# First attention layer of a hybrid transformer kernel: where the next step's difference, its three products and its k mix stand in the order of ScalarE and VectorE

## The chip, the cores and the metric

The kernel runs on the 8 cores of one Trainium2 chip. Each core computes one sequence of the batch of 8 (2048 tokens of 1024 features) and the cores exchange nothing. The metric is the device time in microseconds of the slowest core. In the text PE is TensorE, DVE is VectorE, ACT is ScalarE, POOL is GpSimd and SP is SyncE, which issues most transfers.

## The reference

Four blocks, each added to its input: a first attention, a feed-forward block, a second attention, the same feed-forward block again. The change touches only the first attention, which is a recurrence over time:

```python
x_prev = jnp.pad(x, ((0, 0), (1, 0), (0, 0)))[:, :-1]      # x is normalized per token
k = (x * mix_k + x_prev * (1.0 - mix_k)) @ Wk.T
v = (x * mix_v + x_prev * (1.0 - mix_v)) @ Wv.T
r = jax.nn.sigmoid((x * mix_r + x_prev * (1.0 - mix_r)) @ Wr.T)
def step(carry, kv):                 # per token, 16 heads of 64
    sa, sb = carry
    kt, vt = kv
    eu = jnp.exp(u + kt)
    num = sa + eu * vt
    den = sb + jnp.maximum(eu.sum(-1, keepdims=True), 1e-06)
    ek = jnp.exp(kt)
    return (ew * sa + ek * vt, ew * sb + ek.sum(-1, keepdims=True)), num / den
return r * wkv @ Wo.T
```

The feed-forward block (1024 to 4096 to 1024) uses weights that are rounded to -1, 0 and 1 after a division by their mean absolute value, so all of w1 and w2 (32 MB) are read once for the mean and once again to be rounded. The kernel does both beside the first attention.

## The kernel before, in words

**Steps.** The first attention runs in 8 steps, `gg` = 0 to 7, of 256 tokens (two tiles `t` of 128). Each engine has its own program, written out by hand, with semaphores between them; an engine works through its list in order, so a wait stops everything behind it on that engine. Within a step the 1024 features go in four blocks `j` of 256.

**What a step needs, in order of data.** DVE takes the statistics of the two tiles (`norm`), POOL the root, ACT writes the normalized tile `axln` (`norm`, L960). TensorE transposes it (L598) and ACT copies it to `x3` (`x_evac`, L966), which holds the tokens and, in column 0, the last token of the step before. DVE computes `dif`, token minus token before (`difference`, L1232). ACT multiplies it by the mix constants, 8 instructions for each of k, v and r (`product`, L976, into `xk`, `xv`, `xr`), and DVE adds the token before to each (`mix`, L1238, semaphores v_mk, v_mv, v_mr). TensorE then forms the projections k, v and r, four blocks each (`proj`, L608, 16 matmuls a block).

**What follows the projections.** ACT takes the exponential of k (`exp_k`, L984) and the tanh of r (`tanh_r`, L990). TensorE sums the exponentials by head (`head_sums`, L621; it waits for all four), DVE forms the reciprocal of the denominators (`denominators`, L1247 to L1267), TensorE spreads it over the features (`inverse_rows`, L636 and L637). DVE forms the numerators with two scans a block (`numerators`, L1276 to L1289) and multiplies numerator, reciprocal and gate (`gate`, L1297 and L1303, which waits for the tanh). TensorE projects the result (`output`, L653) in the next step, behind that step's head sums, and DVE adds it to the input (`residual`, L1244). ACT's x copies of the next step's tiles wait for the transposes, which stand on TensorE behind those outputs and the first r block.

**Where things stand in a step of TensorE.** k blocks 0 to 3, v block 0, head sums, four output blocks of the step before, r block 0, transposes for the next step, v block 1, inverse rows 0, then r, v and inverse rows in turn. The projections and outputs share five PSUM banks in that order, so a block waits until the fifth block before it has been read: k block 2 for the tanh of r block 2, k block 3 for the numerators of v block 3, v block 0 for the tanh of r block 3.

**The weights beside it.** ACT's `quant(gg, spot)` and DVE's `ternary(gg, spot)` are pieces of the weights' work. In steps 0 to 3 (32 pieces of 1 MB) ACT sums absolute values (L932); spots 4 and 6 hold two pieces. From step 4 on, 64 half pieces (512 KB) are scaled and rounded, 5 of 8 by ACT (L952 and, one spot later, L942), 3 of 8 by DVE (L1197, L1202). SP loads them in one fixed order; each load waits (L284, L294) until its buffer's last reader is done, and the first half piece waits for the last sum (L291).

**The orders that the change edits.** On ACT, in `attn_a_scalar`: exponentials 0 and 1, the r product of the same step, exponentials 2 and 3, quant 0, norms and copies of the next step, quant 1, tanh 0, quant 2 to 4, tanh 1, k product of the next step, quant 5, tanh 2, quant 6, v product, tanh 3, quant 7. On DVE, in `attn_a_vector`: gate 0, numerators 1, ternary 3, difference of the next step, ternary 4, gate 1, ternary 5, numerators 2, ternary 6, k mix of the next step, gate 2.

Of the kernel before, what the change touches and what calls it, by code (L numbers as in the profile page):

```python
# [137 lines left out]
def build(stack):  # L138
# [9 lines left out]
    g = {n: stack.enter_context(nc.sbuf_tensor(n, s, d)) for n, s, d in SB_KEEP}  # L148
# [777 lines left out]
    def attn_a_scalar(e):  # L926
# [43 lines left out]
        def product(gg, m, done, used):  # L970
            e.wait_ge(S["v_dif"], gg + 1)
            if gg:
                e.wait_ge(S[used], 4 * gg)
            xm = (g["xk"], g["xv"], g["xr"])[m]
            for ic in range(NIC):
                i = e.activation(xm[:, 256 * ic:256 * ic + 256], g["dif"][:, 256 * ic:256 * ic + 256], Act.Identity,  # L976
                                 bias=0.0, scale=g["mixc"][:, 8 * m + ic:8 * m + ic + 1])
            i.then_inc(S[done], 1)
# [7 lines left out]
        def tanh_r(gg, j):  # L986
            e.wait_ge(S["p_r"], 4 * gg + j + 1)
            if 4 * gg + j >= 2:
                e.wait_ge(S["v_g"], 4 * gg + j - 1)
            e.activation(th[:, 512 * (j % 2):512 * (j % 2) + 512], a_bank("r", gg, j), Act.Tanh,  # L990
                         scale=0.5).then_inc(S["a_th"], 1)
# [13 lines left out]
        e.activation(decr[:, 0:1], decr[:, 2:3], Act.Exp, scale=-1.0)  # L1005
        e.activation(dec[:, 8:16], dec[:, 8:16], Act.Exp)
        e.activation(decr[:, 1:2], decr[:, 1:2], Act.Exp).then_inc(S["a_dec"], 1)
        for gg in range(8):
            exp_k(gg, 0)
            exp_k(gg, 1)  # L1010
            product(gg, 2, "a_pr", "p_r")
            exp_k(gg, 2)
            exp_k(gg, 3)
            quant(gg, 0)
            if gg < 7:
                norm(2 * gg + 2)
                norm(2 * gg + 3)
                x_evac(2 * gg + 2)
                x_evac(2 * gg + 3)
            quant(gg, 1)  # L1020
            if gg:
                tanh_r(gg, 0)
            if gg == 0:
                tanh_r(gg, 0)
            quant(gg, 2)
            quant(gg, 3)
            quant(gg, 4)
            tanh_r(gg, 1)
            if gg < 7:
                product(gg + 1, 0, "a_pk", "p_k")  # L1030
            quant(gg, 5)
            tanh_r(gg, 2)
            quant(gg, 6)
            if gg < 7:
                product(gg + 1, 1, "a_pv", "p_v")
            tanh_r(gg, 3)
            if gg == 7:
                x_quant(e, 0)
                x_whole(e, 0)
            quant(gg, 7)  # L1040
# [132 lines left out]
    def attn_a_vector(e, step, after):  # L1173
# [54 lines left out]
        def difference(gg):  # L1228
            e.wait_ge(S["a_axt"], 2 * gg + 2)
            if gg:  # L1230
                e.wait_ge(S["a_pr"], gg)
            e.tensor_tensor(out=g["dif"][:].rearrange("p (a q) -> p a q", q=256), in0=x3[:, :, 1:257],  # L1232
                            in1=x3[:, :, 0:256], op=Alu.subtract).then_inc(S["v_dif"], 1)
# [36 lines left out]
        def numerators(gg, j):  # L1270
            q = 4 * gg + j
            o = 512 * (j % 2)
            e.wait_ge(S["p_v"], q + 1)
            if q >= 2:
                e.wait_ge(S["v_g"], q - 1)
            e.tensor_tensor(out=pn[:, o:o + 512], in0=ek[:, 512 * j:512 * j + 512], in1=a_bank("v", gg, j),  # L1276
                            op=Alu.mult).then_inc(S["v_p"], 1)
            e.wait_ge(S["v_p"], q + 1)
            for half in range(2):
                b = 2 * j + half  # L1280
                step(e.tensor_tensor_scan(out=sa[:, 257 * b + 1:257 * b + 257],  # L1281
                                          data0=dec[:, b:b + 1].to_broadcast([128, 256]),
                                          data1=pn[:, o + 256 * half:o + 256 * half + 256],
                                          initial=sa[:, 257 * b:257 * b + 1], op0=Alu.mult, op1=Alu.add))
            after()
            for half in range(2):
                b = 2 * j + half
                pv = pn[:, o + 256 * half:o + 256 * half + 256]
                step(e.scalar_tensor_tensor(out=pv, in0=pv, scalar=dec[:, 8 + b:9 + b],  # L1289
                                            in1=sa[:, 257 * b:257 * b + 256], op0=Alu.mult, op1=Alu.add))  # L1290
# [30 lines left out]
        for gg in range(8):  # L1321
# [21 lines left out]
            if gg:  # L1343
                residual(2 * gg - 2)
                residual(2 * gg - 1)
            ternary(gg, 2)
            if gg:
                gate(gg, 0)
            numerators(gg, 1)
            ternary(gg, 3)  # L1350
            if gg < 7:
                difference(gg + 1)
            if gg == 0:
                gate(gg, 0)
            if gg in (3, 4):
                wscale(gg - 3)
            ternary(gg, 4)
            gate(gg, 1)
            ternary(gg, 5)
            if gg == 7:  # L1360
# [2 lines left out]
                x_stats(e, 0, step, after)  # L1363
            numerators(gg, 2)
            ternary(gg, 6)
            if gg < 7:
                mix(gg + 1, g["xk"], "a_pk", "v_mk")
            else:
                x_center(e, 0, step, after)
            gate(gg, 2)  # L1370
            if gg < 7:
# [302 lines left out]
```

## Time and profile before

| | |
|---|---|
| median of 3 runs | 1691.38 us (1691.23 to 1780.83) |
| the profiled execution's own time | 1692.75 us |
| its span, slowest core (core 2) | 1691.7 us |
| spans of the 8 cores | 1678.9 to 1691.7 us |
| busy on core 2 | PE 1515.7, DVE 1189.5, ACT 950.7, POOL 243.2 us |
| mean granted TensorE clock, core 2 | 0.946 |

The profile is of one execution, on its slowest core; the span runs from its first to its last instruction and lies 1.05 us under the execution's own time. The first attention takes the first 403 us or so of the span. Its steps follow each other at some 45 to 50 us. Times of rows are us from the start of the span.

### The profile page before, as it was taken

What the parts mean: (1) busy time and instruction counts of PE and PEld (TensorE: products, weight loads), DVE (VectorE), ACT (ScalarE), POOL (GpSimd) and SP (SyncE); (2) the same over time, 40 slices, a digit from 0 to 9 for tenths busy, and PEclk for the clock granted to TensorE, in tenths of its full rate; (3) what the DMA queues carried; (4) which work ended last, traced back from release to release, by engine and by line L of the source; (5) the groups of instructions that cost most, each with busy time, mean ns of one, the idle gap of its engine ahead of it and who ended that gap; (6) DMA issues with size and microseconds to landing.
All of it is one profiled execution on the core that took longest, in us unless ns stands there. A gap on an engine that the chain in (4) does not pass through costs nothing.

```text
span 1691.7 us, 27930 instructions; the slowest of 8 cores (1678.9 to 1691.7 us)
## 1 busy us (share of the span) xinstructions
PE 1515.7 (90%) x9268; PEld 826.4 (49%) x9268; DVE 1189.5 (70%) x2119; ACT 950.7 (56%) x1298; POOL 243.2 (14%) x272
## 2 busy tenths in 40 slices
PE   2778878976999999999988899999789999999998
PEld 2555545652344444444446566666334444444443
DVE  3677789888777777777744566655677777777773
ACT  4588878784645464646525444544246464646552
POOL 1010000001122212121101111111121212121210
PEclk9898888876899999999999999999789999999999
DMA  9999597573245555553263655555633433333323
GB/s 173 242 294 312 204 286 208 161 229 107 50 112 102 123 107 120 111 120 87 39 175 71 125 126 126 125 126 126 150 81 70 98 77 92 78 91 80 89 51 87
DMA packets 292574, 221.28 MB, mean 131 GB/s; under 512 B 240448, under 2 KB 240704, under 8 KB 292432
## 3 DMA queue, kind: packets, MB, share of 16 engines
q1 hardware_dynamic: 280208, 190.65, 44.0%
q0 software_dynamic: 12224, 28.84, 8.6%
q8 instruction: 77, 1.26, 0.3%
q14 instruction: 65, 0.53, 0.1%
HBM read 147.09 MB, written 31.46 MB: 106 GB/s over the span
## 4 chain that ended last, share of the span: by engine, by line
PE 65%; DVE 12%; ACT 8%; issue 7%; DMA 6%; SPq 1%; DVEq 0%; POOL 0%; ACTq 0%; POOLq 0%
PE pb L709 23%; PE pb L722 21%; PE pb L763 6%; PE pb L653 2%; PE pb L608 2%; PE pbf L803 2%; PE pb L803 2%; PE pb L787 2%; DMA kf<-kfT 1%; PE pbf L819 1%; PE pb L819 1%; ACT w L932 1%; ACT kfT L1121 1%; ACT xr L976 1%; DVE sa L1281 1%
## 5 line engine op out<-in xcount | busy, mean ns | idle before, releaser
L709 PE MATMUL pb<-w,xqT 128*128 128x512 fp8e4 x2048 | 456.1, 384 | 10.7 <-DVE hbuf L1443 8.1
L722 PE MATMUL pb<-w,hqT 128*128 128x512 fp8e4 x2048 | 450.2, 381 | 3.7 <-DVE xt L1428 3.7
L709 PEld LDWEIGHTS pb<-w,xqT 128*128 128x128 bf16 x2048 | 200.2, 99 | 264.5 <-issue 46.5
L722 PEld LDWEIGHTS pb<-w,hqT 128*128 128x128 bf16 x2048 | 201.0, 98 | 248.0 <-issue 14.5
L1066 ACT ACTIVATE hbuf<-hbuf 128x1024 f32<-128x1024 f32 x128 | 135.1, 1056 | 294.4 <-DVE hbuf L1443 290.4
L1060 ACT ACTIVATE hq<-hq,cst 128x1024 bf16<-128x1024 f16 x128 | 136.5, 1137 | 64.6 <-DVE hq L1476 64.6
L1071 ACT ACTIVATE sqjunk<-hbuf 128x1024 fp8e4<-128x1024 f32 x128 | 135.3, 1057 | 11.7
L1443 DVE SCALAR_TENSOR_TENSOR hbuf<-pb,warena 128x512 f32<-128x512 f32 x128 | 93.7, 747 | 51.4 <-PE pb L709 48.6
L1443 DVE SCALAR_TENSOR_TENSOR hbuf<-pb,fx,b1r 128x512 f32<-128x512 f32 x128 | 93.8, 747 | 50.7 <-PE pb L709 47.9
L763 PE MATMUL pb<-xnT,warena 128*128 128x256 bf16 x1024 | 119.9, 277 | 10.0 <-DMA xnT<-xln 6.4
L763 PEld LDWEIGHTS pb<-xnT,warena 128*128 128x128 bf16 x1024 | 99.6, 99 | 25.5 <-issue 12.8
L608 PE MATMUL pb<-xk,warena 128*128 128x256 bf16 x416 | 59.6, 314 | 33.8 <-DVE xk L1238 33.8
L1450 DVE TENSOR_REDUCE warena<-hbuf 128x1 f32<-128x1024 f32 x64 | 77.6, 1212 | 4.1 <-ACT hbuf L1066 2.1
L1450 DVE TENSOR_REDUCE fx<-hbuf 128x1 f32<-128x1024 f32 x64 | 77.6, 1212 | 2.8 <-ACT hbuf L1066 0.9
L560 POOL TENSOR_TENSOR xt<-xt,b2r 128x1024 f32<-128x1024 f32 x32 | 74.8, 2339 | 0.0
L1104 ACT ACTIVATE qT<-pb,bqk 128x256 bf16<-128x256 f32 x64 | 26.8, 470 | 84.3 <-PE pb L763 84.3
L608 PEld LDWEIGHTS pb<-xk,warena 128*128 128x128 bf16 x416 | 46.1, 112 | 46.5 <-issue 35.7
L653 PE MATMUL pb<-warena,gT 128*128 128x512 bf16 x200 | 52.1, 420 | 15.8 <-DVE gT L1303 15.8
L608 PE MATMUL pb<-xv,warena 128*128 128x256 bf16 x416 | 53.4, 285 | 12.9 <-DVE xv L1238 6.5
L932 ACT ACTIVATE w<-w 128x2048 f32<-128x2048 f32 x32 | 60.9, 1910 | 5.2 <-DMA w<-w_t 5.2
L1121 ACT ACTIVATE qfT<-pb,cst 128x512 bf16<-128x512 f32 x64 | 38.7, 687 | 35.4 <-PE pb L787 35.4
L608 PE MATMUL pb<-xr,warena 128*128 128x256 bf16 x416 | 56.5, 296 | 0.0
(229 smaller groups left out, 2201.6 us busy)
## 6 DMA issues: line engine op xcount, KB each, us to landing
w<-w_t SPq DMA_DIRECT2D x32, 1024.0 KB, 19.8
xt<-r_hbm SPq DMA_DIRECT2D x53, 512.0 KB, 4.6
w<-w_t SPq DMA_DIRECT2D x30, 512.0 KB, 9.4
stage<-w_t SPq DMA_DIRECT2D x28, 512.0 KB, 8.1
r_hbm<-xt SPq DMA_DIRECT2D x25, 512.0 KB, 3.1
y<-xt SPq DMA_DIRECT2D x16, 512.0 KB, 3.2
r_hbm<-xt POOLq DMA_DIRECT2D x8, 512.0 KB, 8.1
xt<-x POOLq DMA_DIRECT2D x8, 512.0 KB, 10.6
```

Of the source, the lines that this page charges most:

```text
L560: e.tensor_tensor(out=r, in0=r, in1=b2r[:], op=Alu.add).then_inc(S["g_b2"], 1)
L608: i = e.matmul(bank[:, 256 * half:256 * half + 256], W[:, o:o + 128], xm[:, 256 * ic:256 * ic + 256], start=(ic == 0), stop=(ic == NIC - 1))
L653: m = e.matmul(a_bank("o", gg + 1, 2 * i + half), gT[:, 256 * ic + 128 * i:256 * ic + 128 * i + 128], proj_rhs(3, ic, half), start=(ic == ...
L709: m = e.matmul(pb[cb % 4][:], xqT[n % 2][:, 128 * ic:128 * ic + 128], W8[:, 4096 * cb + 512 * ic:4096 * cb + 512 * ic + 512], start=(ic == ...
L722: m = e.matmul(pb[4 + oh][:], hqT[:, 128 * hc:128 * hc + 128], W8[:, o:o + 512], start=(hc == 0), stop=(hc == 31))
L763: m = e.matmul(bk[:, 256 * half:256 * half + 256], W[:, o:o + 128], xnT[:, 256 * ic:256 * ic + 256], start=(ic == 0), stop=(ic == NIC - 1))
L932: e.activation(b, b, Act.Abs, accum_out=g["wacc"][:, i:i + 1]).then_inc(S["a_wq"], 1)
L1060: e.activation(hqb[:, 1024 * j:1024 * j + 1024], hq16[:, 1024 * j:1024 * j + 1024], Act.Identity, bias=cst[:, 1:2], scale=1.0).then_inc(S[ ...
L1066: e.activation(hj, hj, Act.Gelu).then_inc(S["a_gl"], 1)
L1071: e.activation(g["sqjunk"][:], hb[:, 1024 * j:1024 * j + 1024], Act.Square, accum_out=fx[:, o:o + 1], saturate=False).then_inc(S["a_hs"], 1)
L1443: e.scalar_tensor_tensor(out=hb[:, 512 * cb:512 * cb + 512], in0=pb[cb % 4][:], scalar=fx[:, o + 22:o + 23], in1=b1r[:, 512 * cb:512 * cb ...
L1450: step(e.tensor_reduce(out=fx[:, o:o + 1], in_=hb[:, 1024 * j:1024 * j + 1024], axis=AX, op=Alu.max, apply_absolute_value=True))
```

## The change

Nothing is computed differently. On DVE, in steps 1 to 6, the difference of the next step moves from behind ternary 3 to ahead of gate 0, and the k mix of the next step from behind ternary 6 to ahead of gate 1; step 0 keeps its order. On ACT the r product moves from between exponentials 1 and 2 of its own step to behind tanh 3 of the step before (step 0's own: ahead of exponential 0), the k product from behind tanh 1 to behind tanh 0, the v product from behind quant 6 to behind quant 4; tanh 1 moves from behind quant 4 to behind quant 2, and tanh 2 stands ahead of quant 5 instead of behind it. The numerators get a wait for the exponential that they read, since the r mix no longer implies it.

```diff
@@ attn_a_scalar
+        product(0, 2, "a_pr", "p_r")
         for gg in range(8):
             exp_k(gg, 0)
             exp_k(gg, 1)
-            product(gg, 2, "a_pr", "p_r")
             exp_k(gg, 2)
             exp_k(gg, 3)
             quant(gg, 0)
...
             quant(gg, 1)
-            if gg:
-                tanh_r(gg, 0)
-            if gg == 0:
-                tanh_r(gg, 0)
+            tanh_r(gg, 0)
+            if gg < 7:
+                product(gg + 1, 0, "a_pk", "p_k")
             quant(gg, 2)
+            tanh_r(gg, 1)
             quant(gg, 3)
             quant(gg, 4)
-            tanh_r(gg, 1)
-            if gg < 7:
-                product(gg + 1, 0, "a_pk", "p_k")
-            quant(gg, 5)
-            tanh_r(gg, 2)
-            quant(gg, 6)
             if gg < 7:
                 product(gg + 1, 1, "a_pv", "p_v")
+            tanh_r(gg, 2)
+            quant(gg, 5)
+            quant(gg, 6)
             tanh_r(gg, 3)
+            if gg < 7:
+                product(gg + 1, 2, "a_pr", "p_r")
@@ numerators
+            e.wait_ge(S["a_ek"], q + 1)
             e.wait_ge(S["p_v"], q + 1)
@@ attn_a_vector
             ternary(gg, 2)
+            if 0 < gg < 7:
+                difference(gg + 1)
             if gg:
                 gate(gg, 0)
             numerators(gg, 1)
             ternary(gg, 3)
-            if gg < 7:
+            if gg == 0:
                 difference(gg + 1)
-            if gg == 0:
                 gate(gg, 0)
             if gg in (3, 4):
                 wscale(gg - 3)
             ternary(gg, 4)
+            if 0 < gg < 7:
+                mix(gg + 1, g["xk"], "a_pk", "v_mk")
             gate(gg, 1)
...
             numerators(gg, 2)
             ternary(gg, 6)
-            if gg < 7:
+            if gg == 0:
                 mix(gg + 1, g["xk"], "a_pk", "v_mk")
-            else:
+            elif gg == 7:
                 x_center(e, 0, step, after)
             gate(gg, 2)
```

## Rows read from the trace of the kernel before

**Rows 1.** The stretches of steps 3, 4 and 6: length, busy us (instructions), clock, DMA.
```profile
166.00:210.00 44.00, 36.33 (x266) 25.76 (x266) 31.72 (x60) 36.15 (x56) 3.29 (x6) 0.88 0.64 219
...
210.00:258.00 48.00, 35.34 (x248) 24.72 (x249) 40.59 (x69) 39.27 (x60) 3.29 (x6) 0.82 0.93 274
...
305.00:355.00 50.00, 39.34 (x255) 26.39 (x253) 42.82 (x68) 37.56 (x52) 2.71 (x4) 0.75 0.58 186
```

**Rows 2.** ACT in order of time, step 3: start, us, instruction, [idle before <- releaser].
```profile
182.88 1.94 ACT L966 ACTIVATE x<-pb 128x1024 bf16<-128x1024 bf16 x2 [7.85 <-PE pb L598]
184.70 1.91 ACT L932 ACTIVATE w<-w 128x2048 f32<-128x2048 f32 x1
186.59 0.60 ACT L990 ACTIVATE th<-pb 128x512 bf16<-128x512 f32 x1
...
195.12 3.29 ACT L976 ACTIVATE xk<-dif,mixc 128x256 bf16<-128x256 bf16 x8
...
214.16 1.07 ACT L984 ACTIVATE ek<-pb 128x512 bf16<-128x512 f32 x2
```

**Rows 3.** TensorE in order of time, step 3 and the start of step 4.
```profile
200.51 9.20 PE L608 MATMUL pb<-xk,warena 128*128 128x256 bf16 x64 [4.16 <-DVE xk L1238]
...
215.60 0.80 PE L621 MATMUL pb<-ek,headsum 128*16 128x256 bf16 x3 [3.18 <-ACT ek L984]
```

**Rows 4.** DVE in order of time, step 4, about its first gate.
```profile
229.99 0.69 DVE L1297 TENSOR_TENSOR pn<-pn,pb 128x512 f32<-128x512 f32 x1 [1.72 <-PE pb L637]
232.44 0.69 DVE L1303 SCALAR_TENSOR_TENSOR gT<-th,pn 128x512 bf16<-128x512 bf16 x1 [1.76 <-ACT th L990]
```

**Rows 5.** DVE in order of time, step 6, its first and second gate.
```profile
326.27 0.68 DVE L1297 TENSOR_TENSOR pn<-pn,pb 128x512 f32<-128x512 f32 x1
...
339.97 0.69 DVE L1303 SCALAR_TENSOR_TENSOR gT<-th,pn 128x512 bf16<-128x512 bf16 x1 [3.02 <-ACT th L990]
```

**Rows 6.** DVE in order of time, step 7, its first gate.
```profile
374.87 0.69 DVE L1297 TENSOR_TENSOR pn<-pn,pb 128x512 f32<-128x512 f32 x1 [2.02 <-PE pb L637]
```

**Rows 7.** ACT in order of time, the end of step 0.
```profile
68.67 1.91 ACT L932 ACTIVATE w<-w 128x2048 f32<-128x2048 f32 x1 [5.02 <-DMA w<-w_t]
```

**Rows 8.** DVE in order of time, step 1.
```profile
81.82 0.69 DVE L1212 BATCH_NORM_STATS2 ax<-w 128x6 f32<-128x512 f32 x1 [5.46 <-DMA w<-x]
...
97.55 0.67 DVE L1244 TENSOR_TENSOR xt<-pb,xt 128x512 f32<-128x512 f32 x1
...
103.76 1.22 DVE L1232 TENSOR_TENSOR dif<-x 128x2048 bf16<-128x2048 bf16 x1
```

**Rows 9.** ACT in order of time, step 1.
```profile
93.62 1.94 ACT L966 ACTIVATE x<-pb 128x1024 bf16<-128x1024 bf16 x2 [4.22 <-PE pb L598]
```

**Rows 10.** All engines in order of time, step 2.
```profile
124.92 1.07 ACT L984 ACTIVATE ek<-pb 128x512 bf16<-128x512 f32 x2
...
155.88 3.57 PE L608 MATMUL pbf<-xk,warena 128*128 128x256 bf16 x16 [4.40 <-DVE xk L1238]
```

**Rows 11.** DVE in order of time, step 3, its first gate.
```profile
185.56 0.69 DVE L1297 TENSOR_TENSOR pn<-pn,pb 128x512 f32<-128x512 f32 x1 [3.71 <-PE pb L637]
```

**Rows 12.** ACT in order of time, the start of step 4.
```profile
220.18 1.24 ACT L952 ACTIVATE w<-w,cst,fcol 128x1024 f32<-128x1024 f32 x1 [4.94 <-DMA w<-w_t]
```

**Rows 13.** DVE in order of time, step 5, its first gate.
```profile
279.10 0.69 DVE L1297 TENSOR_TENSOR pn<-pn,pb 128x512 f32<-128x512 f32 x1
```

**Rows 14.** ACT in order of time, step 5: first tanh and k product.
```profile
276.32 0.59 ACT L990 ACTIVATE th<-pb 128x512 bf16<-128x512 f32 x1
...
287.16 3.30 ACT L976 ACTIVATE xk<-dif,mixc 128x256 bf16<-128x256 bf16 x8 [0.89 <-DVE dif L1232]
```

**Rows 15.** ACT in order of time, step 6, ahead of its second tanh.
```profile
338.14 1.24 ACT L952 ACTIVATE stage<-stage,cst,fcol 128x1024 f32<-128x1024 f32 x1 [1.88 <-DMA stage<-w_t]
```

**Rows 16.** TensorE in order of time, from the k products of step 7.
```profile
347.26 3.57 PE L608 MATMUL pb<-xk,warena 128*128 128x256 bf16 x16 [9.08 <-DVE xk L1238]
...
360.21 1.21 PE L621 MATMUL pb<-ek,headsum 128*16 128x256 bf16 x8 [0.67 <-ACT ek L984]
```

## The prediction

> **What bounds the kernel now.** I read the times of the cores first, then the chain that ended last, which runs through the first attention layer up to about 403 us of the span and from there on almost wholly through the products of the feed-forward blocks. The change touches only the 8 steps of that first layer, so its worth is that of at most these 403 us. Next come the stretches by step [rows 1]: in step 3, which stands for 1 to 3, no engine is full (36.3 and 36.2 of 44 us on TensorE and ACT), in step 4 DVE has 40.6 of 48 us, in step 6 42.8 of 50. Then I followed each engine's order of time within a step.
>
> Steps 1 to 3 are closed by ACT. In step 3 the copies of the next tiles (x) start at 182.88, and from there to the end of the fourth exponential (214.16 + 1.07 = 215.2) ACT has no idle time: 32.35 us [rows 2]. What follows is TensorE's: head sums, four output blocks, the first r product, the next transposes, then x again at 227.3: about 12 us. Together 44.4 us a step. The two gaps of TensorE, 4.16 us before the k products and 3.18 us before the head sums [rows 3], both lie inside ACT's run. In steps 4 to 6 DVE is the closed chain; its only long waits are 1.72 + 1.76 us about the first gate of step 4 [rows 4], 3.02 us at the second gate of step 6 [rows 5] and 2.02 us at the first gate of step 7 [rows 6].
>
> **The change part by part.** No work is added except one wait.
>
> *The exponentials without the r product between them, steps 1 to 3.* This looks like the gain: the third and fourth exponential no longer stand behind 3.2 us of products, and the head sums wait for them. But the r product stands between x and the head sums in both orders; it only moves ahead of the first exponential. The pieces are two copies (1.82), nine sums of weights at 1.89 (from 184.70 to the tanh at 186.59), four tanh and four exponentials at 0.48, three products at 3.19 [rows 2]: 1.82 + 17.0 + 3.85 + 9.6 = 32.3 before and after. Worth 0 wherever ACT has no idle time from x to the exponentials.
>
> *Step 0.* ACT does idle here, 5.02 us for the first weights [rows 7]. The v product (3.19) stood behind that wait and now stands ahead of it, in time that was idle (the last v projection of the step ends at about 64.6, so it runs until 67.8). The r product comes behind instead, in place of it, and the exponentials of step 1 end at 78.1 rather than 81.3: a gain of 3.2 at the head sums. It doesn't last: in step 1 DVE waits 5.46 us for the input tiles, which come at 81.82 whatever ACT does, and from there its own work runs until the residual at 97.55 + 0.67 = 98.2 [rows 8]. Worth 0.
>
> *The difference ahead of the first gate and the k product behind the first tanh, step 1.* In the new order ACT has x, one sum and the tanh done at 90.4 + 1.8 + 1.9 + 0.5 = 94.6 (or at 97.8, if the 3.2 us had not been gained [rows 9]); DVE comes to the difference at 98.2 and ends it at 99.4 (it takes 1.22) [rows 8]. The k product waits until then, with everything of ACT behind it: the remaining two exponential pairs, products and eight sums, 32.35 - 1.82 - 1.89 - 0.48 = 28.1. The exponentials end at 127.5; before they ended at 124.92 + 1.07 = 126.0 [rows 10]. Price: +1.5. In steps 2 and 3 the difference runs while DVE waited for the first gate anyway (3.71 us in step 3 [rows 11]), ACT is in its sum, and nothing stalls: the shift stays, about +1.2 at the head sums of step 4 (small waits are used up).
>
> *The weights' queue.* SP issues the first half load of the w2/w1 pass when the last sum of step 3 is done. That sum stood ahead of the first exponential at 210.0; now the r product stands before it and the shift is on it: 214.4. Its landing, for which ACT waited 4.94 us until 220.18 [rows 12], goes to about 224.4; with the norms (2.3) the transposes can start at 227.9, while TensorE would reach them at 227.8. Worth 0 to +0.5. Other loads wait for sums that are followed later by their next use: from the second sum of a step to the sum that takes its reload ACT has 19.2 us of work in the new order against 16.0 in the old, a product more. POOL's roots and stores hang on DVE's norms and residuals, which don't move.
>
> *Steps 4 and 5.* DVE's work of a step is the same; the difference (1.15 from start to next start) goes into the wait ahead of the first gate of step 4 [rows 4] and pays back the 1.2 to 1.7 that ACT and TensorE come late. I get the first gate's second operation at 233.6 instead of 232.44, with 1.15 less behind it, and the end of the step's fourth gate where it was, 258.2. In step 5 DVE has no wait there [rows 13]; ACT, though, ends the first tanh at 276.8 and must wait for a difference that ends at 280.3: 3.5 us, against 0.89 before [rows 14]. Its exponentials end at 310.1 instead of 307.6, the transposes of step 6 come some 1.6 later, and DVE, which comes to the difference at 326.3 [rows 5], still doesn't wait (the copies end at 324.8). Worth 0.
>
> *Step 6.* Here is the gain. The second gate waited 3.02 us for the second tanh, which stood behind three groups of weights, two of them with waits for loads (the last of 1.88) [rows 5, 15]. Now only the k product and one group stand before it: difference 326.3 to 327.4, k product to 330.7, group to 333.1, tanh done at 333.6, while DVE reaches the gate at 337.4, with the k mix already done. Of the 3.02, 0.18 stay as the pause between the gate's two operations: -2.84 for DVE. The loads that ACT waited for arrive at 332.7 and about 339.2 (issued behind the difference, +1.1), and ACT comes to them at 336 and 339.2; the third tanh is done at 344.1 when the gate that needs it asks at 345.0. TensorE's k products start when the mix is done, 337.4, not at 347.26 [rows 16], and then are held by the third tanh and by numerators (the last one until 348.5); the v product follows DVE's mix at 353.8, the head sums ACT's last exponential at 357.4 plus 0.3, instead of 360.21 [rows 16]. That is -2.5.
>
> *Step 7 and the end.* DVE's first gate waited 2.02 us [rows 6] for a product that hangs on the head sums: -2.5 for these. Behind it the order is unchanged except for one tanh, which isn't awaited. The *k mix* ahead of the second gate delays this gate by 1.14 in steps 1 to 6; the fourth inverse-row product waits for the gate, but TensorE then has nothing to do before the k products. The *added wait* of the numerators for the exponential is met: the v product that they await too comes behind the exponential's input. Cost 0.
>
> Sum: +1.5 (step 1), -1.5 (absorbed by DVE in step 4), 0 (step 5), -2.5 to -2.8 (step 6): **-2.6 us**. The profiled execution's own time, 1692.75 (span 1691.7), becomes 1690.15; the median of the runs before is 1691.38, so I say **1688.8**.
>
> **The rivals.**
> A, *the head sums gain in full*: if ACT had slack between x and the exponentials, each of steps 1 to 3 would give its 3.19, on top of the 2.5: -12.1, 1679.3. For it stands only TensorE's 3.18 us gap [rows 3]; against it ACT's run without a gap [rows 2].
> B, *step 6 gives nothing*: the wait moves from the second tanh to the third or to a load. The margin there is 0.9 us in my sum, and a landing 3.7 later would use up all the gain. 0 to +1: 1691.9.
> C, *ACT takes DVE's place, slower*: in steps 4 to 6 the third tanh now stands behind the k product, the v product and three groups of weights. I have it done at 249.8, 296.5 and 344.1, and the gate asks at 250.8, 297.6 and 345.0. If ACT comes more than 1 us later than I think (the 3.5 us wait for the difference in step 5, the load that lands 4 us later in step 4), the excess goes into DVE's chain, up to some 1.5 to 2 us a step, and the gain of step 6 is lost too: +4.5, 1695.9.
> D, *the clock*: in step 2 TensorE sat idle for 4.40 us, and the first 16 k matmuls after it took 3.57 us instead of 1.91 [rows 10]; in step 6, after 9.08 us, 3.57 as well [rows 16]. That lay beside ACT's run. If the gap ahead of the k products closes and the one ahead of the head sums grows, the 1.66 us fall on head sums and outputs, which ACT's next x awaits: 3 steps, +5.0, less the 1.7 that DVE's waits in step 4 still hide, and -2.5: +0.8, 1692.2. The same behaviour is told by the Trainium skill, "TensorE: Matmul & The Clock Gate", section "HAM oscillation — how this bites in real kernels": an engine kept waiting is set back to its half rate and the next group starts cold. By that rule the change would be worth nothing; by the rows, where the gap ahead of the head sums was about 3.1 before and is 3.4 in my sum, little changes.
>
> **How the numbers follow.** Forecast 0.48 (its own range 1686.5 to 1690.5), A 0.12, B 0.20, C 0.13, D 0.07. The range reaches from near A, since a part of it could come in one step (a single 3.19 more is 1685.6, two are 1682.4), to nearly C: 1681 to 1695. About 2% is what a measurement of this kernel can tell from no change, that is 34 us; all cases lie within 13, and even all of TensorE's idle time in steps 1 to 3 is 8 us a step, 24 in all. Faster 0.02, same 0.96, slower 0.02.
>
> **What would show it.** In the changed profile: the gap ahead of the k products gone in every step, the head sums of steps 1 to 3 no earlier (first at about 78, then 127.8, 172, 216.8) and ACT without a gap from x to the exponentials in steps 2 and 3; in step 1 a wait of ACT for the difference of 1.5 to 4.6 us, in step 5 one of about 3.5; no wait of DVE for the second tanh in step 6; the outputs of step 7 some 2.5 us sooner. Wrong would be a head-sum chain that shortens in every step, or a DVE wait for the third tanh in steps 4 to 6.

## The result, and the profile after

| | before | after |
|---|---|---|
| median, first comparison (20 runs each) | 1694.32 us | 1687.79 us |
| ratio, first comparison | | 0.9956 [0.9937, 0.9975] |
| ratio, the same pair again, twice | | 0.9997 [0.9982, 1.0012] and 0.9998 [0.9986, 1.0009] |
| own time and span of the profiled execution | 1692.75, 1691.7 us | 1689.33, 1688.3 us |
| busy on core 2: PE, DVE, ACT, POOL | 1515.7, 1189.5, 950.7, 243.2 us | 1512.7, 1190.2, 950.4, 245.9 us |

The ratios leave out executions in which one die ran at a lower clock, so they aren't the quotients of the medians. All three lie far inside 2%, so this is no change. The first comparison has the changed kernel 0.44% (7 us) lower; in the two later ones there is no difference. So the layer itself has to be read, on all 8 cores and in several executions. The table gives the start of the head sums of each step (number n are those of step n, behind which TensorE does the outputs of step n - 1), the start of the first feed-forward product after the layer as its end, and how much each stretch between two of these marks changed. All are means over the 8 cores of 2 profiles of the kernel before and 3 of the changed one, in us from the span's start; the stretch under step 0 runs from the start of the span.

```
head sums            1       2       3       4       5       6       7     end
before            82.58  128.22  172.57  217.08  263.80  310.36  361.37  411.64
after             79.53  130.00  174.60  219.45  267.26  313.97  361.85  412.32
stretch          step 0  step 1  step 2  step 3  step 4  step 5  step 6  step 7
change of it      -3.05   +4.83   +0.25   +0.34   +1.09   +0.15   -3.13   +0.20
```

The single profiles end at 411.56 and 411.72 before, at 411.37, 412.78 and 412.81 after. The forecast -2.6 would be 409.0; none comes near. The layer gains 3 us in step 0 and 3 us in step 6, loses 4.8 us in step 1 and 1.8 in steps 2 to 5, and ends where it ended, or 0.7 us later.

The stretches by step on core 2, which answer to [rows 1] (length, busy time of PE, PEld, DVE, ACT and POOL with their instructions, granted clock, DMA share, GB/s; each is as long as before and starts 5 to 7 us later, as the rows of its step do on this core):

```profile
172.00:216.00 44.00, 39.82 (x258) 26.73 (x257) 30.19 (x56) 34.09 (x53) 4.15 (x6) 0.78 0.54 183
217.00:265.00 48.00, 38.13 (x264) 26.16 (x263) 40.70 (x70) 36.69 (x56) 4.19 (x6) 0.86 0.89 276
310.00:360.00 50.00, 37.18 (x263) 26.16 (x264) 45.27 (x71) 41.65 (x60) 2.71 (x4) 0.90 0.59 194
```

DVE does as much in the stretch of step 4 as before (40.70 us against 40.59) and more in that of step 6 (45.27 against 42.82), where it waits less; the granted clock is lower in step 3 on this core (0.78 against 0.88) and higher in steps 4 and 6. None of it says what the layer gained; for that the waits have to be followed. ACT in order of time in step 3, core 2 (start, length, line, operation, count, idle time before it and who ended it), the answer to [rows 2] and [rows 12]:

```profile
189.03 1.94 ACT L966 ACTIVATE x<-pb 128x1024 bf16<-128x1024 bf16 x2 [9.91 <-PE pb L598]
...
192.75 0.60 ACT L990 ACTIVATE th<-pb 128x512 bf16<-128x512 f32 x1
193.22 3.30 ACT L976 ACTIVATE xk<-dif,mixc 128x256 bf16<-128x256 bf16 x8
...
214.28 3.31 ACT L976 ACTIVATE xr<-dif,mixc 128x256 bf16<-128x256 bf16 x8
...
219.37 2.04 ACT L984 ACTIVATE ek<-pb 128x512 bf16<-128x512 f32 x4
229.29 1.24 ACT L952 ACTIVATE w<-w,cst,fcol 128x1024 f32<-128x1024 f32 x1 [7.88 <-DMA w<-w_t]
```

From x to the end of the fourth exponential ACT still has no gap: 221.41 - 189.03 = 32.38 us, against 32.35 before. The k product stands earlier in it, the r product too; its length is the same. TensorE in the same step, core 2, the answer to [rows 3]:

```profile
205.04 8.58 PE L608 MATMUL pb<-xk,warena 128*128 128x256 bf16 x64
216.67 3.03 PE L608 MATMUL pbf<-xv,warena 128*128 128x256 bf16 x16 [3.06 <-DVE xv L1237]
221.77 1.87 PE L621 MATMUL pb<-ek,headsum 128*16 128x256 bf16 x8 [2.06 <-ACT ek L984]
```

The 4.16 us gap ahead of the k products [rows 3] is gone, on every core and in every step from 2 to 6. In its place stands a wait of 3.06 us for the v mix, and on six of the 8 cores (not on core 2) one of 2.3 us for a tanh inside the k products; the head sums still wait for ACT. (Core 2 was the slowest here: its head sums of this step start 2.7 us behind the mean.)

ACT in steps 0 and 1, core 2, the answer to [rows 7, 9, 10]:

```profile
65.42 3.30 ACT L976 ACTIVATE xv<-dif,mixc 128x256 bf16<-128x256 bf16 x8 [4.05 <-PE pb L608]
...
76.56 1.06 ACT L984 ACTIVATE ek<-pb 128x512 bf16<-128x512 f32 x2
...
91.83 1.94 ACT L966 ACTIVATE x<-pb 128x1024 bf16<-128x1024 bf16 x2 [2.96 <-PE pb L598]
...
95.55 0.60 ACT L990 ACTIVATE th<-pb 128x512 bf16<-128x512 f32 x1
99.05 3.30 ACT L976 ACTIVATE xk<-dif,mixc 128x256 bf16<-128x256 bf16 x8 [2.91 <-DVE dif L1231]
...
127.52 1.07 ACT L984 ACTIVATE ek<-pb 128x512 bf16<-128x512 f32 x2
```

DVE on the same core in step 1, the answer to [rows 8]:

```profile
81.29 0.69 DVE L1211 BATCH_NORM_STATS2 ax<-w 128x6 f32<-128x512 f32 x1 [5.25 <-DMA w<-x]
...
97.69 1.21 DVE L1231 TENSOR_TENSOR dif<-x 128x2048 bf16<-128x2048 bf16 x1
```

The exponentials of step 1 are done by 78.6, 3 us sooner, and DVE waits for the input tiles until 81.29, as before. From there ACT waits 2.91 us for the difference, and its last exponential of the step ends at 128.6 instead of 126.0.

DVE about the first gate of step 4, core 2, the answer to [rows 4]:

```profile
237.19 1.23 DVE L1231 TENSOR_TENSOR dif<-x 128x2048 bf16<-128x2048 bf16 x1 [1.61 <-ACT x L966]
...
239.84 0.69 DVE L1303 SCALAR_TENSOR_TENSOR gT<-th,pn 128x512 bf16<-128x512 bf16 x1 [0.82 <-ACT th L990]
```

DVE in step 6, core 2, its difference, k mix and second gate, the answer to [rows 5]:

```profile
332.79 1.22 DVE L1231 TENSOR_TENSOR dif<-x 128x2048 bf16<-128x2048 bf16 x1
...
342.99 1.22 DVE L1237 TENSOR_TENSOR xk<-xk,x 128x2048 bf16<-128x2048 bf16 x1
...
344.99 0.69 DVE L1303 SCALAR_TENSOR_TENSOR gT<-th,pn 128x512 bf16<-128x512 bf16 x1 [0.18 <-DVE pn L1297]
```

ACT in the same step, the answer to [rows 15]:

```profile
334.16 3.30 ACT L976 ACTIVATE xk<-dif,mixc 128x256 bf16<-128x256 bf16 x8 [2.63 <-DVE dif L1231]
...
346.07 1.24 ACT L952 ACTIVATE stage<-stage,cst,fcol 128x1024 f32<-128x1024 f32 x1 [0.32 <-DMA stage<-w_t]
```

DVE's 3.02 us for the second tanh have become its own 0.18. ACT waits for the difference instead, and the load it waited for [rows 15] costs 0.32. TensorE there, the answer to [rows 16]:

```profile
345.89 3.59 PE L608 MATMUL pb<-xk,warena 128*128 128x256 bf16 x16
...
355.21 1.91 PE L608 MATMUL pb<-xk,warena 128*128 128x256 bf16 x16 [1.58 <-DVE pn L1276]
360.75 3.43 PE L608 MATMUL pb<-xv,warena 128*128 128x256 bf16 x16 [3.63 <-DVE xv L1237]
364.78 1.03 PE L621 MATMUL pb<-ek,headsum 128*16 128x256 bf16 x8 [0.60 <-ACT ek L984]
```

The k products no longer wait 9.08 us for their mix. Their last block waits 1.58 us for the numerators, and the v products wait 3.63 us for the v mix.

### The profile page after: what moved, and what is told of

It is laid out like the page before. It is cut to its first block, busy times and chain, and to the rows that moved or that the text cites. A ratio compares the mean times of both kernels' runs of the same rounds, so it can differ in the third digit from the quotient of the medians.

```text
span 1688.3 us, 27931 instructions; the slowest of 8 cores (1677.7 to 1688.3 us)
## 1 busy us (share of the span) xinstructions
PE 1512.7 (90%) x9237; PEld 827.8 (49%) x9268; DVE 1190.2 (70%) x2119; ACT 950.4 (56%) x1298; POOL 245.9 (15%) x272
## 3 DMA queue, kind: packets, MB, share of 16 engines
q8 instruction: 77, 1.26, 0.3%
## 4 chain that ended last, share of the span: by engine, by line
PE 66%; DVE 11%; DMA 8%; ACT 7%; issue 6%; SPq 1%; DVEq 0%; POOL 0%; ACTq 0%; POOLq 0%
PE pb L722 23%; PE pb L709 23%; PE pb L763 6%; DMA warena<-wr_t 2%; PE pbf L803 2%; PE pb L803 2%; PE pb L608 2%; ACT w L932 2%; PE pb L787 2%; PE pb L653 1%; PE pbf L819 1%; PE pb L819 1%; ACT kfT L1120 1%; DVE sa L1281 1%; DMA kf<-kfT 1%
## 5 line engine op out<-in xcount | busy, mean ns | idle before, releaser
L709 PE MATMUL pb<-w,xqT 128*128 128x512 fp8e4 x2048 | 451.4, 382 | 14.5 <-DVE hbuf L1446 12.3
L608 PE MATMUL pb<-xv,warena 128*128 128x256 bf16 x416 | 60.5, 309 | 20.8 <-DVE xv L1237 14.6
L608 PEld LDWEIGHTS pb<-xv,warena 128*128 128x128 bf16 x416 | 45.0, 110 | 32.3 <-issue 22.8
```

Of the source, the lines that this page charges most:

```text
L608: i = e.matmul(bank[:, 256 * half:256 * half + 256], W[:, o:o + 128], xm[:, 256 * ic:256 * ic + 256], start=(ic == 0), stop=(ic == NIC - 1))
L709: m = e.matmul(pb[cb % 4][:], xqT[n % 2][:, 128 * ic:128 * ic + 128], W8[:, 4096 * cb + 512 * ic:4096 * cb + 512 * ic + 512], start=(ic == ...
```

## Experiments

"End" is the start of the first feed-forward product, mean of the 8 cores of the run's profile; ratios are to the kernel before on the same chip. Three groups shared a chip: the first four below, then the four from the late r product on, then the last four.

**The pair again.** No edit; the changed kernel, and beside it the kernel before.

> The changed kernel once more, for a second profile of its 8 cores. My theory (gains only in step 6, 1.5 us lost in step 1): head sums of step 2 start 1.5 us later than before on the mean of the cores, and the first feed-forward product 2 to 3 us sooner. The first profile had -0.2 us there, with a lower granted clock on cores 2 and 3 in steps 2 to 5; theory: that was the clock of that execution, so the mean now lies between -1 and -4. Rival (the gain of 4 to 7 us in the medians comes from the first attention): -4 or more.

> The kernel before, unchanged, for a second profile. It tells how much the start of the first feed-forward product varies from one execution to the next: the mean of the 8 cores was 411.6 us. Theory: within 1.5 us of it. Rival: before's medians are higher because the first profile of before was a lucky one, then 413 or more.

Measured: ratio 0.9997 [0.9982, 1.0012], end 412.78; the kernel before, one run of 1689.69, end 411.72. The 7 us didn't come back, and the end is neither 2 to 3 us sooner nor 4. Of the first comparison's profiles the mean span after the layer is 1271.3 us with the change and 1272.5 without it; in the repeats 1273.4 and 1272.8 with it, 1272.1 without. As far as one profile of each can show, the 7 us aren't in the layer, and what little lies behind it varies in code that is the same in both kernels.

**Only the r product moved.** In the kernel before:

```
+        product(0, 2, "a_pr", "p_r")
         for gg in range(8):
...
-            product(gg, 2, "a_pr", "p_r")
...
             tanh_r(gg, 3)
+            if gg < 7:
+                product(gg + 1, 2, "a_pr", "p_r")
...
+            e.wait_ge(S["a_ek"], q + 1)
```

> Of the change only the r product moves (behind the fourth tanh of the step before, with the added wait of the numerators). My theory: the product lies between the x copies and the head sums in both orders, so nothing is gained in steps 1 to 3 (head sums of steps 2, 3 and 4 within 1 us of before) and the end of the layer within 1 us. Rival A (the head sums gain 3.2 us a step): head sums of step 4 some 9 us sooner, the end about 10 us sooner.

Measured: 1.0006 [0.9992, 1.002], end 415.57. Head sums 2, 3 and 4 start at 128.94, 173.36 and 218.03; in the unchanged kernel on the same chip at 128.89, 173.33 and 217.76. The last exponentials don't stand behind 3.2 us of product any more, three steps long, and nothing is gained there, as expected. But the end comes 3.8 us later than in the unchanged kernel on the same chip, where no more than 1 us was expected: step 4 loses 3.3 us. ACT at the end of step 3, core 5:

```profile
218.72 2.03 ACT L984 ACTIVATE ek<-pb 128x512 bf16<-128x512 f32 x4
228.91 1.24 ACT L952 ACTIVATE w<-w,cst,fcol 128x1024 f32<-128x1024 f32 x1 [8.16 <-DMA w<-w_t]
```

The last sum of step 3 stands behind the r product here, so the half loads of step 4 come later. ACT's mean wait for the first of them is 5.97 us instead of 2.64, and between the copies and the last exponential of step 4 it waits for further ones, 3.46 us in the mean instead of 0.24. With the old place of the second tanh the second gate of step 4 waits for it and starts at 248.1 in the mean instead of 245.3. This part alone makes the layer 4 us longer.

**Only the second tanh moved.** In the kernel before:

```
             quant(gg, 2)
+            tanh_r(gg, 1)
             quant(gg, 3)
             quant(gg, 4)
-            tanh_r(gg, 1)
```

> Of the change only the second tanh moves, from behind the three groups of weights to behind the first of them; k product, difference and all else as before. My theory: the 3.0 us wait of DVE for the second tanh in step 6 goes, and with it 2 to 3 us of the layer. Rival B (the wait moves to another tanh or to a load): less than 1 us. Rival 2 (the gain comes from the k product and the difference): less than 1 us too, and the wait for the second tanh gone.

Measured: 1.001 [0.9998, 1.0022], end 417.01, 5.3 us later than the unchanged kernel on the same chip, where 2 to 3 us less were expected. ACT in step 1, core 2 (a row of the same size stands in step 6, 5.22 us at 336.58):

```profile
105.13 0.60 ACT L990 ACTIVATE th<-pb 128x512 bf16<-128x512 f32 x1 [5.20 <-PE pb L608]
```

The tanh moved ahead of two sums of weights now waits for a product that isn't there. In the changed kernel the k product fills this time. DVE's wait for the second tanh in step 6 is gone on every core (0.18 us), as expected, but the stretch of step 6 is only 0.4 us shorter (50.57 us against 51.01 in the kernel before): the gain of step 6 isn't had by the tanh alone.

**The r product still later.** In the changed kernel:

```
             tanh_r(gg, 3)
-            if gg < 7:
-                product(gg + 1, 2, "a_pr", "p_r")
...
             quant(gg, 7)
+            if gg < 7:
+                product(gg + 1, 2, "a_pr", "p_r")
```

> The changed kernel with the r product one place later, behind the last group of weights (quant 7) instead of ahead of it. In the changed kernel ACT waits 6.1 to 6.3 us at the start of step 4 for the first half load, against 2.5 to 2.8 before. Theory: the load waits for the last sum of step 3, and that sum stood behind 3.2 us of product; so this wait falls by about 3, and the copies of step 4 come sooner by up to 1.5 us; head sums 1 to 4 as in the changed kernel within 0.5. Rival: the load is late because of the transfers' own queue; the wait stays above 5.

Measured: 1.0001 [0.9974, 1.0028], end 412.07. ACT from step 3 into step 4, core 6:

```profile
214.65 3.31 ACT L976 ACTIVATE xr<-dif,mixc 128x256 bf16<-128x256 bf16 x8
217.84 2.04 ACT L984 ACTIVATE ek<-pb 128x512 bf16<-128x512 f32 x4
220.01 1.24 ACT L952 ACTIVATE w<-w,cst,fcol 128x1024 f32<-128x1024 f32 x1
...
232.26 1.95 ACT L966 ACTIVATE x<-pb 128x1024 bf16<-128x1024 bf16 x2 [8.75 <-PE pb L598]
```

ACT's mean wait for the first half load falls from 5.8 to 2.8 us (from 5.75, 5.92 and 5.89 in the changed kernel's profiles), on this core to nothing. The copies of step 4 don't come sooner, 232.11 in the mean instead of 231.53, 232.14 and 231.04: they wait for the transposes, not for this load. The later half loads do count. Between the copies and the last exponential of step 4 ACT waits 0.19 us in the mean, where the changed kernel has 0.60, 0.95 and 1.87 and the kernel before 0.02 and 0.24, and the stretch of step 4 is 46.63 us, as before (46.71), instead of 47.81. At the end this hardly shows, because head sums 1 come at 81.95 instead of 79.53, outside the 0.5 us that were expected: the r product now stands behind the last sum of step 0 and that sum's load.

**The k product behind one more sum.** In the changed kernel:

```
             tanh_r(gg, 0)
+            quant(gg, 2)
             if gg < 7:
                 product(gg + 1, 0, "a_pk", "p_k")
-            quant(gg, 2)
             tanh_r(gg, 1)
```

> The changed kernel with the k product one place later, behind the second group of weights (quant 2), where ACT waited for the difference. Theory: of ACT's wait in step 1 (3.3 to 4.0 us on the mean) 1.9 go, and in steps 5 and 6 what there is; head sums of step 2 are 1.5 to 1.9 us sooner than in the changed kernel, those of step 4 too. Rival (the loss of step 1 lies with TensorE and the input tiles): head sums of step 2 unchanged within 0.5.

Measured: 0.9983 [0.9965, 1.0001], end 413.16. ACT in step 1, core 5:

```profile
102.22 3.30 ACT L976 ACTIVATE xk<-dif,mixc 128x256 bf16<-128x256 bf16 x8 [1.07 <-DVE dif L1231]
...
107.50 0.60 ACT L990 ACTIVATE th<-pb 128x512 bf16<-128x512 f32 x1 [1.98 <-PE pb L608]
```

The wait for the difference shrinks (mean 3.33 and 3.99 to 1.38 us), and the second tanh, now with only the product ahead of it, takes up 1.35 us of mean wait for its own input. Head sums 2 start at 130.32 instead of 130.00. That is the number that the rival gave, while the rows show the reason: the wait has moved, not gone. No gain in the layer.

**The input tiles first.** In the changed kernel, the queue that loads them:

```
+        for t in (4, 5):
+            e.dma_start(out=xa(t), in_=xv_[:, t, :]).then_inc(S["d_x%d" % t], 16)
         for i in range(4):
             load_whole(e, i)
-        for t in (4, 5):
-            e.dma_start(out=xa(t), in_=xv_[:, t, :]).then_inc(S["d_x%d" % t], 16)
```

> The changed kernel with the two input tiles of step 1 (tiles 4 and 5) loaded ahead of the first four 1 MB pieces of weights instead of behind them. In the changed kernel DVE waits 7 to 8 us for them in step 1 (4 to 5 before). Theory: the gain of 3.2 us at the head sums of step 1 is lost at this wait, and with the tiles there it stays: step 1 takes 4 us less or more, head sums of step 2 at 126 instead of 129 to 130.6, and the end of the layer is 3 to 4 us sooner. Rival (the weights' transfers set steps 1 and 2): the first weights come later, ACT waits for them by the same amount, and the head sums of step 3 are where they were.

Measured: 0.9972 [0.9952, 0.9992], end 411.30. DVE doesn't wait for the tiles any more and ACT not for the difference of step 1. But the sums of step 0 do wait for weights; ACT, core 2:

```profile
73.57 1.91 ACT L932 ACTIVATE w<-w 128x2048 f32<-128x2048 f32 x1 [4.89 <-DMA w<-w_t]
```

Head sums 1 go from 79.5 to 83.33, head sums 2 from 130.0 to 127.91: of the 4.8 us that step 1 lost, the wait and its cause are seen, and 1.0 us is left at the end, no more than the profiles of one kernel differ by. Expected were 126 at head sums 2 and 3 to 4 us at the end: the rival's price, the later weights, takes most of it.

**One sum of weights out of ACT's run.** In the changed kernel:

```
             exp_k(gg, 3)
+            if 0 < gg < 4:
+                quant(gg - 1, 7)
             quant(gg, 0)
...
-            quant(gg, 7)
+            if gg > 2:
+                quant(gg, 7)
```

> The changed kernel with the last sum of weights of steps 0, 1 and 2 behind the next step's exponentials, where ACT waits 8 us for the transposes, instead of ahead of them. Theory (ACT's run from the copies to the exponentials closes steps 1 to 3): one sum less in the run is 1.9 us less at the head sums of steps 1, 2 and 3, 3.8 to 5.7 in all at those of step 3. Rival (the transfers, busy for 0.98 of steps 1 and 2, or TensorE close them): less than 2 in all at the head sums of step 3.

Measured: 0.9959 [0.9931, 0.9986], end 406.54: 5.8 us before the changed kernel's 412.32, nearly all of it there at head sums 4 (213.54 against 219.45). ACT, core 4:

```profile
169.04 1.55 ACT L984 ACTIVATE ek<-pb 128x512 bf16<-128x512 f32 x3
...
181.44 1.95 ACT L966 ACTIVATE x<-pb 128x1024 bf16<-128x1024 bf16 x2 [4.79 <-PE pb L598]
```

TensorE there:

```profile
167.75 3.35 PE L608 MATMUL pb<-xv,warena 128*128 128x256 bf16 x16 [2.97 <-DVE xv L1240]
171.04 1.04 PE L621 MATMUL pb<-ek,headsum 128*16 128x256 bf16 x8
172.24 1.67 PE L653 MATMUL pbf<-warena,gT 128*128 128x512 bf16 x7 [0.16 <-issue]
```

A sum of 1.9 us goes from the closed run into ACT's wait for the transposes (7.6 to 8.5 us in the mean of a step, now 4.8 and 5.0), and ACT's run of step 2 becomes 30.53 us long in the mean instead of 32.38. Head sums 3, ahead of which all three sums have left the run, come 4.4 us sooner, within the 3.8 to 5.7 expected.

The three sums are 5.7 us, but they aren't the whole of the 5.8. Steps 0 to 3 give 1.15, 0.06, 3.15 and 1.55 us, and in step 3 ACT's run is as long as before (32.37 us). What is shorter as well, in steps 2 and 3, is TensorE's way from the head sums to the transposes: 9.71 and 9.79 us in the mean at a granted clock of 0.99 and 0.98, against 11.21 and 11.33 at 0.85 and 0.84 in the changed kernel's profiles. The head sums there wait 0.7 and 0.2 us for ACT instead of 2.4 and 2.3. So about 3 us come from the sums (1.15 and 1.85) and about 3 go with the clock (1.50 and 1.54).

**The changed kernel a third time, the sum alone, and all together.** The first run has no edit. The second has the last experiment's edit in the kernel before. The third is the changed kernel with that edit and the input tiles first.

> The changed kernel a third time, with 5 rounds, since two comparisons gave 0.9956 and 0.9997. Theory (the first attention is no shorter: 412.1 us on the mean of two profiles, against 411.6 of two of before): 412 plus or minus 1 here, and a ratio whose interval holds 1.000 or lies just under it. Rival (a true gain of 0.4% that the first profiles missed): a ratio under 0.998, with its place in the part ahead of 412 us.

> The kernel before, with one edit only: the last sum of weights of steps 0, 1 and 2 stands behind the next step's exponentials. On top of the changed kernel this gave 5.5 us (end of the layer 406.5). Theory (ACT's run closes steps 1 to 3 in both orders): about the same from before, 1.9 us less a step, end 406 to 407.5. Rival (it needs the change, since TensorE's k products come too late in the order before): under 2 us, end 410 or more.

> The changed kernel with both edits: the input tiles of step 1 first, and the last sum of steps 0 to 2 behind the exponentials. Theory: the two act on different waits (DVE's for the tiles in step 1, ACT's run in steps 1 to 3), so head sums of step 3 come near 168 (170.25 with the sums alone, 172.25 with the tiles alone), end 404 to 406. Rival (the transfers bind once both are in): no better than the sums alone, 406.5 or more.

Measured: 0.9998 [0.9986, 1.0009], end 412.81; 0.9974 [0.9962, 0.9987], end 408.63; 0.9951 [0.9934, 0.9968], end 404.99. The late sum is worth 3.0 us without the change (from 411.64) and 5.8 with it; without the change an end of 406 to 407.5 was expected, and the rival's 410 or more isn't what came out either. On 4 of the 8 cores ACT now waits for loads of weights in its run of step 2 (1.66 us in the mean of all), so that the run is hardly shorter, 32.22 us against 32.40 and 32.61. About 2.5 of the 3.0 us are again the way from the head sums to the transposes, 9.63 and 9.72 us in steps 2 and 3 against 10.82 and 11.02 before, at a granted clock of 1.00 and 0.99 against 0.89 and 0.87. With both edits the head sums 4 start at 211.27 and the layer ends 1.5 us sooner than with the late sum alone. The median is 1683.44 us against 1692.58 of the changed kernel on the same chip; the ratios with and without the tiles first, 0.9951 and 0.9959, aren't told apart by their intervals.

**DVE's order as before, ACT's as changed.** In the changed kernel:

```
-            if 0 < gg < 7:
-                difference(gg + 1)
             if gg:
                 gate(gg, 0)
             numerators(gg, 1)
             ternary(gg, 3)
+            if gg < 7:
+                difference(gg + 1)
             if gg == 0:
-                difference(gg + 1)
                 gate(gg, 0)
```

and the k mix back behind ternary 6.

> The changed kernel with DVE's half of the change undone: ACT in its new order, difference and k mix in their old places. Theory: ACT, which has the k product behind the first tanh, must wait for a difference that ends some 9.4 us after the copies start, where it is ready after 4.2: about 5 us a step in steps 1 to 3, so the head sums of step 4 come 10 to 16 us later than in the changed kernel (219.6), and the kernel is slower by over 0.5%. Rival (the place of the difference doesn't matter, ACT's other waits take it up): under 4 us later.

Measured: 1.0205 [1.0181, 1.0229], median 1726.91 us, end 450.37: slower, though the interval leaves open whether by more than 2%. ACT in step 2, core 2:

```profile
160.84 3.30 ACT L976 ACTIVATE xk<-dif,mixc 128x256 bf16<-128x256 bf16 x8 [5.25 <-DVE dif L1231]
```

Steps 2 and 3 lose about this wait and step 1 more, 7 us; head sums 4 start at 237.72, 18.3 us late, more than the 10 to 16 expected. ACT's new order needs DVE's new order, which isn't a gain by itself but the condition for ACT's.

## Why the time was right and the sum was not

The time, the range and "within 2%" held: the first median lies 1.0 us from 1688.8. But the forecast's mechanism was worth -2.6 us at the end of the layer, and there +0.7 stands (2 profiles against 3, which scatter by 1.4 us; zero isn't excluded, -2.6 is met by none). Of the later ratios' intervals the one just holds the 0.9985 that -2.6 us would be, the other just doesn't; the first ratio has more than the forecast. That a median near 1688.8 came out is thus partly luck. By its steps:

- *Exponentials without the r product, 0 in steps 1 to 3*: held. ACT's run is 32.38 us against 32.35, and moving the r product alone gave nothing at head sums 2 to 4. Taking a sum of 1.9 us out of the run of step 2 made it 1.85 us shorter. Rival A is refuted.
- *Step 0, 3.2 gained and lost at the input tiles*: held, -3.05, and DVE waits until 81.29 as before. Loading the tiles first took the wait away.
- *Step 1, ACT waits for the difference, +1.5 at head sums 2*: nearly. +4.83 after -3.05 leaves +1.78; the waits are 3.33, 3.99 and 3.66 us in the mean (forecast 1.5 to 4.6). I had read the kernel before on core 2 alone, where ACT doesn't wait for this difference; in the mean of the cores it already waited 1.96 and 1.19 us.
- *Steps 2 and 3, nothing*: +0.25 and +0.34, where -0.3 was said. The kind is that of rival D, the size a part of it. My sum had the wait ahead of the head sums grow to 3.4 us; in the mean it shrank, from 3.0 or 3.1 to between 2.1 and 2.6. And the block behind this wait was at the low clock on most cores before the change too. On core 0 the head sums of step 2 had waited 3.08 us in the changed kernel's profile and 3.07 in the first of the kernel before. Changed kernel, first output block (same columns as in the table of stretches; the clock is the last but two):

```profile
124.00:128.00 4.00, 0.92 (x9) 0.58 (x8) 3.23 (x10) 4.00 (x7) 2.00 (x2) 1.00 0.99 320
128.40:131.80 3.40, 3.40 (x10) 1.19 (x9) 3.01 (x7) 2.98 (x4) 0.00 (x0) 0.50 0.99 348
131.80:136.00 4.20, 4.20 (x21) 1.91 (x20) 3.71 (x7) 0.00 (x0) 0.00 (x0) 1.00 0.99 341
```

and the kernel before:

```profile
123.00:127.70 4.70, 1.58 (x13) 1.01 (x13) 3.95 (x10) 4.70 (x10) 1.10 (x2) 1.00 0.99 329
127.80:131.00 3.20, 3.19 (x15) 1.46 (x15) 2.91 (x6) 2.71 (x4) 0.00 (x0) 1.00 0.98 343
```

  After practically the same wait the granted clock is 0.50 (1.2 GHz) in one, 1.00 (2.4 GHz) in the other, and 10 matmuls take 3.4 us in the one, 15 take 3.2 in the other. From the head sums to the transposes it takes 11.30 us with the change (mean of steps 2 to 4, three profiles) and 10.98 without (two), so +0.3 a step, not the 1.66 that rival D priced. In the two kernels with the late sum alone, whose head sums wait less, it is 9.6 to 9.8 us in steps 2 and 3 at a granted clock of 0.98 to 1.00. So most of the cold group's price, 1.2 to 1.4 us a step, was already paid in the kernel before. The Trainium skill, "TensorE: Matmul & The Clock Gate", section "HAM oscillation — how this bites in real kernels", has such an engine fall back to its half rate while it waits and start the next group cold. The trace agrees with it after this wait on core 0 of the one kernel, and not on core 0 of the other; nor is the kernel the reason, since within the profile of the kernel before six cores have 0.85 in the mean of this stretch of step 2 and two have 1.00, all after 3.0 or 3.1 us.
- *Step 4, the shift is absorbed by DVE*: **this is the step that failed.** I had the end of the step's fourth gate unchanged. Its mark, the v mix behind it, comes 1.57 us later in the mean (259.30 and 260.59 before; 261.06, 261.88 and 261.61 after). Term by term: the copies of step 4 come 2.6 us later where I had 1.8; the gate's waits take up 0.36 of it where I had 0.6, since the difference itself now waits for the copies, 1.61 us in the row above, and the gate then only 0.82; and from there to the v mix it is 0.68 us shorter, not 1.15. At the head sums the stretch of step 4 is 1.09 us longer.
- *The half load, 0 to +0.5*: too small. ACT waits 5.75, 5.92 and 5.89 us for it (2.57 and 2.64 before). The copies behind it don't come later for that, but the half loads that follow it are late too, and ACT waits for them between the copies and the exponentials, 0.60, 0.95 and 1.87 us against 0.02 and 0.24. With the r product behind the last sum these waits fell to 0.19 us and the 1.09 us of step 4 were gone at the head sums (46.63 us against 46.71 before).
- *Step 5, nothing*: +0.15 at the head sums, but +0.53 on DVE. ACT's wait for the difference, which I put at 3.5 us, is 1.26 and 0.68.
- *Step 6, -2.84 on DVE, -4.0 at the head sums (they come 1.5 late and leave 2.5 early)*: right in kind, too large. DVE's interval is 2.06 us shorter, that of the head sums 3.13. The 3.02 us were core 2's; the mean of the cores was 2.46 and 2.41. With 1.57 + 0.53 - 2.06 DVE's chain comes out of step 6 where it was (356.5 and 356.6).
- *Rivals B and C*: the gain of step 6 was there and no third tanh was late, so neither is what happened. With what steps 1 to 5 cost, the sum is that of B (0 to +1) and of D (+0.8), by other steps than theirs.

Open: what made the first comparison's 7 us. Its profiles don't show them in the layer, and the same pair gave 0.9997 and 0.9998 afterwards.

## What to carry to other kernels

Look for the engine that has no gap between the input and the output of a step, and add up its run: an instruction that moves within the run is worth nothing, however long others wait at its end, and one that moves from the run into the same engine's wait shortens the run by its length, as long as no other wait opens in the run (1.9 us moved, the run 1.85 shorter; without the change, loads took it back on half of the cores). A sum that matches isn't yet a cause: three sums of 5.7 us were moved and 5.8 us gained, but 3 of these went with TensorE's clock, which the stretches step by step show and the total doesn't. Before taking a gain from a wait, ask over all cores how long it is, and what the moved work had as cover in its old place: here the tanh alone ran into 5.2 us, ACT's order without DVE's into 5.25 us a step. A slack that is to absorb a delay is reckoned after the change, with the new order's waits in it.

## What was not expected of the hardware

After 3.07 and 3.08 us of wait for ACT the next output block ran at a granted clock of 1.00 in one execution and 0.50 in another, on core 0 of both kernels and with the same instructions in the block. And the ratio of one and the same pair of kernels came out as 0.9956 [0.9937, 0.9975] once and as 0.9997 and 0.9998 twice, so that the interval of one comparison is narrower here than what a repeat gives.
